# Layer 0's masked attention with a positive and a negative mask and four products of 33 columns

### Which function is being tuned?

```python
seq = (x @ W_seq).reshape(N, H, DH)
score1 = jnp.einsum('nhd,d->hn', seq, a1)
score2 = jnp.einsum('nhd,d->hn', seq, a2)
scores = score1[:, :, None] + score2[:, None, :]
scores = jax.nn.leaky_relu(scores, negative_slope=ALPHA)
scores = scores + (1.0 - adj)[None, :, :] * MASK_VAL
attn = jax.nn.softmax(scores, axis=-1)
hidden = jnp.einsum('hij,jhd->ihd', attn, seq).reshape(N, D_IN)
```

### Which lines change?

Layer 0 takes the form of layer 1: a positive mask beside the negative one, and per piece four products of 33 columns. The scale of the low part becomes 512, ScalarE does 14 comparisons of a head and VectorE 2 (before 11 and 5), and the loop's body has eight heads, in both layers, since the accumulators' banks now repeat after eight.

```diff
-LO = (2048.0, 512.0)
+LO = (512.0, 512.0)
...
-    split = i == 1
+    split = True
...
-            with every(pe, 0, H, 4) as h0:
-                for j in range(4):
+            with every(pe, 0, H, 8) as h0:
+                for j in range(8):
...
-    k.on_dve = ((1, 1, 1, 2), (0, 0, 0, 1))
+    k.on_dve = ((0, 0, 1, 1), (0, 0, 0, 1))
```

### What did one profiled run look like?

How to read it: one execution, slowest core, us unless ns; L and a number is a source line. 1 busy time by engine, 2 the same in 40 slices (tenths; PEclk the granted TensorE clock), 3 DMA queues, 4 the chain that set the end, 5 groups by cost and what they waited for, 6 DMA issues and landing times. The chain is left out here.

```text
span 1519.5 us, 42574 instructions
## 1 busy us (share of the span) xinstructions
PE 1306.5 (86%) x19096; PEld 957.1 (63%) x19096; DVE 1058.9 (70%) x1340; ACT 837.1 (55%) x680; POOL 98.9 (7%) x119
## 2 busy tenths in 40 slices
PE   5896499998998996868866999999698579999999
PEld 3553499998998993424336999999543234444444
DVE  7786699899899883885766989898555866321101
ACT  2551699888888950334549999896133524200000
POOL 1121200000000001300000000000000211000000
PEclk9996699999999998978987999999799889999999
DMA  8661110101011105114331000000420030000001
GB/s 332 231 212 46 56 58 34 55 31 58 30 58 37 52 3 215 56 50 140 108 135 42 31 32 32 32 31 4 149 115 0 1 111 1 0 0 0 35 35 41
DMA packets 33420, 102.21 MB, mean 67 GB/s; under 512 B 3528, under 2 KB 4424, under 8 KB 27976
## 3 DMA queue, kind: packets, MB, share of 16 engines
q1 hardware_dynamic: 30880, 91.17, 16.5%
q0 software_dynamic: 2368, 8.39, 1.6%
HBM read 78.39 MB, written 21.17 MB: 66 GB/s over the span
## 5 line engine op out<-in xcount | busy, mean ns | idle before, releaser
L737 ACT ACTIVATE neg<-abc,bc 128x2048 int8<-128x2048 f32 x296 | 566.3, 1989 | 49.2 <-PE att_ps L868 37.5
L866 PE MATMUL att_ps<-pair,AT 128*128 128x66 f16 x4096 | 374.2, 193 | 51.7 <-DVE neg L784 41.2
L866 PEld LDWEIGHTS att_ps<-pair,AT 128*128 128x128 fp8e4 x4096 | 369.5, 98 | 55.1 <-issue 55.1
L868 PE MATMUL att_ps<-pair,neg 128*128 128x132 f16 x4096 | 374.7, 223 | 0.0
L868 PEld LDWEIGHTS att_ps<-pair,neg 128*128 128x128 fp8e4 x4096 | 371.4, 97 | 0.0
L862 PE MATMUL att_ps<-pair,pos 128*128 128x65 f16 x4096 | 263.6, 194 | 24.0 <-DVE pos L787 20.4
L862 PEld LDWEIGHTS att_ps<-pair,pos 128*128 128x128 fp8e3 (+1 forms) x4096 | 262.1, 97 | 24.7 <-issue 24.1
L862 PE MATMUL att_ps<-pair,neg 128*128 128x65 f16 x4096 | 263.6, 194 | 0.0
L862 PEld LDWEIGHTS att_ps<-pair,neg 128*128 128x128 fp8e3 (+1 forms) x4096 | 262.0, 98 | 0.0
L784 DVE TENSOR_TENSOR neg<-neg,AT 128x2048 int32<-128x2048 int32 x96 | 219.2, 2285 | 18.5 <-ACT neg L737 18.5
L795 DVE TENSOR_TENSOR raw<-att_ps,rc 128x396 f32<-128x396 f32 (+1 forms) x144 | 64.0, 514 | 74.1 <-PE att_ps L862 40.0
(11 more groups left out here) (212 smaller groups left out, 1535.8 us busy)
## 6 DMA issues: line engine op xcount, KB each, us to landing
abc<-a_dram SPq DMA_DIRECT2D x24, 1024.0 KB, 4.6
stage<-in_adj SPq DMA_DIRECT2D x16, 1024.0 KB, 6.9
X<-in_x SPq DMA_DIRECT2D x8, 1024.0 KB, 13.5
a_dram<-a POOLq DMA_DIRECT2D x16, 256.0 KB, 6.1
at_dram<-AT POOLq DMA_DIRECT2D x4, 1024.0 KB, 7.6
x_dram<-X SPq DMA_DIRECT2D x4, 1024.0 KB, 4.3
S<-a_dram SPq DMA_DIRECT2D x16, 256.0 KB, 3.9
AT<-at_dram SPq DMA_DIRECT2D x16, 256.0 KB, 4.9
```

The source lines that it names most:

```text
L737: last = act.activation(neg[:, c, :].bitcast(I8), abc[h % 2][:], ACT.Sign, bias=k.bc[:, 0, c, h:h + 1])
L866: pe.matmul(ps[:, bank, o:o + 2 * W], k.AT8[:, c, cols].bitcast(FP8), pair[b][:, c, 0].rearrange("p l w -> p (l w)"), start=first, stop=la ...
L868: last = pe.matmul(ps[:, bank, o:o + 4 * W], neg[:, c, cols].bitcast(FP8), pair[b][:, c, 1:3].rearrange("p s l w -> p (s l w)"), start=Fal ...
```

### How long did it take before?

| | value |
|---|---|
| time, median of 3 runs | 1525.76 us (1525.64 to 1527.38) |
| the profiled execution: its time, its span | 1521.6 us, 1519.5 us |
| PE busy | 1306.5 us (86%), 19096 products |
| PE weight loads busy | 957.1 us (63%) |
| DVE busy | 1058.9 us (70%) |
| ACT busy | 837.1 us (55%) |
| mean granted clock of TensorE | 0.938 of full speed |

### What was predicted before the run?

ScalarE was taken to bound layer 0's attention, its heads going from about 398 to about 472 us (+74). With about -4 for loop returns and -3 for the first head: 1525.8 + 74 - 7 = about 1592 us, range 1576 to 1634.

### Did it help?

Slower: a run takes 5.7% more time than it did.

The kernel after takes 1613.14 us (median of four runs, 1610.91 to 1615.27), the kernel before on the same chip 1526.4 us. The ratio is 1.0568, with a 95% interval of 1.0549 to 1.0586: 87 us slower. The profiled execution of after has a span of 1611.7 us, that of before 1519.5 us.

What follows compares the result with a forecast made beforehand.

Steps and rivals of the forecast that it cites:

- So ScalarE sets the pace: Layer 0's attention: TensorE's products at 18 to 28 us a head stay under ScalarE's 29.0, 464 us of ScalarE in 16 heads.
- the worse case: Layer 0's products: if 33 columns cost as much as 65, a head takes 32.7 us and the time is 1640 us.
- 14 x 1.989 + 1.126 = 29.0 us: ScalarE's work on a head in layer 0: 14 comparisons and one split, against 23.0 us before.
- The loop of eight heads: TensorE's loop in both attention layers: layer 1 loses its return, layer 0 two of three, about -4 us.
- The first head at a low clock, -3 us: Layer 0's first head, run at a low clock, was to get 3 us shorter.
- VectorE at 26.7 us, under the others: VectorE in layer 0: two comparisons, four ands, four exclusive ors and half the accumulators, estimated at 26.7 us a head.

### Why the kernel became slower, and where the prediction missed

**The cause.** Layer 0's attention took 91.4 us more (492.6 against 401.2), because TensorE's stream of narrow products became its slowest part, at 30.8 us a head against 25.1: twice as many products, which at a quarter to half of the width still took 26.6 ns each where the wider ones had taken 45.8 (busy time over count), and stalls for instructions that come too late. Halving ScalarE's comparisons gained nothing (1622.1 us, with ScalarE waiting 156 us for TensorE), and leaving out half of the products gained 55 us (1557.7 us). Of the 30.8 us, 27.2 are busy time of 1024 products at 26.6 ns; the rest are mostly stalls in which TensorE waited for no other engine, 54.1 us in 81 times over the stage against 10.5 us in 3 before. They come once for about 256 instructions, and 94 of 103 end 1.15 to 1.5 us after a packet of 256 instructions has landed. The products' busy time alone would have stood level with ScalarE, which takes 27.5 us a head; the stalls put TensorE above it. The some 30 us by which even the kernel with half of the products is slower than before are ScalarE's: it has 14 comparisons a head instead of 11.

**The direction and the size.** Forecast were 1592 us with a range of 1576 to 1634, and slower with 96%. Measured were 1613.1 us. The range held, but the 21 us between are not noise: one step was wrong and another mis-sized the other way. That the time came so near is in good part luck.

**"So ScalarE sets the pace": wrong.** This step put the 1024 products of 33 columns at 18 to 28 us a head, under ScalarE's 29.0. Their busy time, 27.2 us, was in that range. But it took a stream without pauses for granted. That holds for 65 columns, where layer 1 shows 40.00 us busy in 40 us; at 33 columns TensorE gets through 256 instructions in about 3.2 us and then mostly stalls 0.25 to 1.0 us, until the next ones are there. With the stalls a head took 30.8 us, and ScalarE waited. The bound given for the worse case (33 columns as dear as 65: 32.7 us a head, 1640 us in all, 1644 by the forecast's own terms) held as a bound, though for another reason than a dear product.

**"14 x 1.989 + 1.126 = 29.0 us": mis-sized.** The mean duration of a comparison was taken for its price. Neighbouring comparisons overlap a little (14 took 26.59 us, 1.90 each, at a mean duration of 1.989), so the price is start to start. The timeline of ScalarE after (start, length of the run, count):

```profile
187.90 26.59 ACT L737 ACTIVATE neg<-abc,bc 128x2048 int8<-128x2048 f32 x14
214.39 1.12 ACT L729 ACTIVATE pair<-vf 128x1056 f16<-128x1056 f32 x1
215.40 26.60 ACT L737 ACTIVATE neg<-abc,bc 128x2048 int8<-128x2048 f32 x14
```

From 187.90 to 215.40 us a head is 27.5 us, and leaving out half of the products showed 27.2 us a head as a whole, 435 us for the stage. The same slip was avoided for TensorE, whose rate was read as busy time over count. With 435 us for the stage instead of 472 and the other terms as they were, the sum would have been about 1556 us, 57 under the measured time, so the two errors partly hid each other.

**The loop of eight heads: right in direction, counted low.** The forecast was about 4 us less from three returns of TensorE's loop that go, one of them in layer 1. The kernel before with this alone became 10 us faster (0.9935 of before), 7.1 us of it in layer 0, the whole of two returns, and layer 1 inside the change took 262.9 us instead of 267.4.

**The first head at a low clock, -3 us: not borne out.** Nothing shows this gain: TensorE's granted clock in the first 10 us of the products was 0.76, where it was 0.85 before. The first product also starts 5.3 us later, for which the forecast had no term. TensorE's wait for the first mask is 30.0 us instead of 25.5; that the first group's four comparisons are now all ScalarE's and an exclusive or stands ahead of the products fits this, but no run shows it apart.

**VectorE at 26.7 us, under the others: right in direction.** It was busy 25.3 us a head. After the first mask TensorE never waited for one of VectorE's masks; VectorE itself idles before taking out the accumulators, 77.4 us in the stage, for TensorE.

**What stays open.** The trace shows that the stalls end a fixed time after an instruction packet lands, that they come by the count of instructions, and that at 32 ns a product they are nearly gone. It does not show what the 1.4 us from the landing to the next load are spent on, nor why the next packet is not under way earlier. With one semaphore increment added behind every 32 products the stage grew by 27.9 us, nearly all of it in longer stalls and not at the increments; why they delay the packets is not known.

### What carries over to other kernels?

Before products are split into more and narrower ones, compare instructions for TensorE, not columns: here 33 columns instead of 65 lowered the price of a product only from 32.1 to 30.1 ns over a stage, so the stage with twice as many products took 91 us more, and leaving half of them out gave 58 us back. Take the price of an instruction from busy time over count, or from start to start, never from its mean duration, for every engine in the sum. And when two engines are nearly level, a change that loads both needs both sums to be exact.

### What did the runs show of the hardware that was not expected?

- Products of 33 columns with their loads start every 25 ns at a granted clock of 1.00 (2.4 GHz), where those of 65 columns start every 32 ns: half the columns, but far more than half the time. The Trainium skill, "TensorE: Matmul & The Clock Gate", section "Back-to-back issue gap", gives an issue floor of about 25 ns for 1 to 64 columns; this trace agrees with it.
- The clock matters little to such products. From 427 to 437 us of after the granted clock was 0.88 and 392 products took all of the 10 us, 25.5 ns each. With half of the products left out the mean granted clock in the stage was 0.62, and the loads of a run of products started 28 ns apart.
- One instruction packet of 16.4 KB moves for every 256 instructions of TensorE (130 packets for 16384 products with their loads). In layer 0 of after, TensorE goes on 1.15 to 1.5 us after a packet has landed in 94 of 103 stalls, so products of 25 ns run dry, 3.2 us for 256 instructions, and those of 32 ns, 4.1 us, hardly ever.
- An increment of a semaphore in TensorE's stream cost a net 101 ns where there were two for every four products (at a granted clock of 0.50), and a net 54 ns (27.9 us for 512) where there was one for 32, though there the loads on both sides of it were only 25 ns apart and the time came as longer stalls.
- A broadcast of 1 MB in the middle of a stream of narrow products can stop TensorE for 1.9 to 3.3 us, though no operand of the products is in it: in five of the seven long stalls an instruction packet started only when the broadcast had ended. Seven of 14 broadcasts did this; with the 14 left out the kernel took 1602.2 us, less by 0.9% of before's time.
